# Step orders of TensorE, ScalarE and VectorE in an eight-core ViT tower kernel

## The edit

Ten lists of step names are changed, and nothing else. In the middle turn TensorE takes half of the next image's embedding (`e.embed0`) ahead of the second group of scores (`a.s1`), `m.turn2` before the other half and `m.l0` before the third group of scores, and `m.spread` before `m.x1`. ScalarE takes `m.l0` before `a.s1`, `m.spread` before `e.qk`, and `m.combine` (which waits for GpSimd's subtraction) between `m.x0` and `m.x1` where it stood after `e.v`. VectorE takes `m.norm2` right after `a.s0`, `m.x0` before `a.weigh1` and `m.x1` before `e.k`. In the first turn `e.q2` and `a.w0` change places on TensorE, as do the spreads and `a.weigh0` on VectorE, and ScalarE takes `a.v` and `e.qk` earlier. In the last turn `a.w1` goes behind `m.dturn`, `a.proj` ahead of `m.x1` and `m.x3` behind `z.turn2`, with corresponding moves on the other two engines. The numbers of filler matmuls stay as they are.

```diff
--- before.py
+++ after.py
@@ -944,32 +944,31 @@
 
 
 
-        PE_ORDER = ["a.s0", "a.v", "n.x3", "a.s1", "e.embed0", "e.embed1", "m.turn2", "a.s2", "m.l0", "m.l1", "m.l2",
+        PE_ORDER = ["a.s0", "a.v", "n.x3", "e.embed0", "a.s1", "m.turn2", "e.embed1", "m.l0", "a.s2", "m.l1", "m.l2",
                     "a.p0", "e.turn1", "m.l3", "e.q0", "e.q1", "e.q2", "a.p1", "m.dturn", "a.w0", "a.p2", "m.tokmax",
-                    "m.x0", "a.w1", "m.x1", "m.spread", "a.proj", "m.x2"]
-        ACT_ORDER = ["a.s0", "m.turn2", "a.s1", "m.l0", "m.l1", "m.l2", "a.p0", "e.turn1", "m.l3", "a.s2", "a.p1",
-                     "m.dturn", "a.p2", "e.qk", "m.spread", "m.x0", "m.x1", "m.x2", "e.v", "m.combine", "m.x3"]
-        DVE_ORDER = ["a.s0", "n.x3", "a.s1", "m.norm2", "e.embed", "a.s2", "e.norm1", "m.slot0", "m.slot1", "m.shift1",
-                     "m.slot2", "m.shift2", "e.spread0", "e.spread1", "m.tokpart", "a.weigh0", "m.tokmax", "a.weigh1",
-                     "m.x0", "e.k", "a.proj", "m.x1", "m.x2"]
+                    "m.x0", "a.w1", "m.spread", "m.x1", "a.proj", "m.x2"]
+        ACT_ORDER = ["a.s0", "m.turn2", "m.l0", "a.s1", "m.l1", "m.l2", "a.p0", "e.turn1", "m.l3", "a.s2", "a.p1",
+                     "m.dturn", "a.p2", "m.spread", "e.qk", "m.x0", "m.combine", "m.x1", "m.x2", "e.v", "m.x3"]
+        DVE_ORDER = ["a.s0", "m.norm2", "n.x3", "a.s1", "e.embed", "a.s2", "e.norm1", "m.slot0", "m.slot1",
+                     "m.shift1", "m.slot2", "m.shift2", "e.spread0", "e.spread1", "m.tokpart", "a.weigh0", "m.tokmax",
+                     "m.x0", "a.weigh1", "m.x1", "e.k", "a.proj", "m.x2"]
         PE_EARLY = ["e.turn1", "e.q0", "e.q1", "e.q2"]
         ACT_EARLY = ["e.turn1", "e.squares", "e.qk"]
         DVE_EARLY = ["e.embed", "e.norm1", "e.spread0", "e.spread1", "e.squares", "e.k"]
         PE_FIRST = ["e.embed0", "e.embed1", "a.s0", "a.v", "a.s1", "a.s2", "a.p0", "e.turn1", "a.p1", "e.q0", "e.q1",
-                    "a.w0", "e.q2", "a.p2", "a.w1", "a.proj"]
-        ACT_FIRST = ["a.s0", "a.s1", "a.p0", "a.v", "e.turn1", "a.p1", "a.s2", "a.p2", "e.qk", "e.v"]
-        DVE_FIRST = ["e.embed", "a.s0", "a.s1", "a.s2", "e.norm1", "e.phi", "a.weigh0", "e.spread0", "e.spread1",
+                    "e.q2", "a.w0", "a.p2", "a.w1", "a.proj"]
+        ACT_FIRST = ["a.s0", "a.v", "a.s1", "a.p0", "e.turn1", "a.p1", "a.s2", "e.qk", "a.p2", "e.v"]
+        DVE_FIRST = ["e.embed", "a.s0", "a.s1", "a.s2", "e.norm1", "e.phi", "e.spread0", "e.spread1", "a.weigh0",
                      "a.weigh1", "e.k", "a.proj"]
-        PE_LAST = ["a.s0", "a.v", "n.x3", "a.s1", "m.turn2", "a.s2", "m.l0", "a.p0", "m.l1", "a.p1", "m.l2",
-                   "m.l3", "a.p2", "a.w0", "a.w1", "m.dturn", "m.x0", "m.x1", "a.proj", "m.x2", "m.x3", "z.turn2",
-                   "z.l0", "z.l1", "m.tokmax", "z.d0", "z.l2", "z.x0", "z.d1", "m.spread", "z.l3", "z.x1", "z.d2",
-                   "z.d3", "z.x2"]
-        ACT_LAST = ["a.s0", "m.turn2", "a.s1", "m.l0", "a.p0", "a.s2", "m.l1", "a.p1",
-                    "m.l2", "m.l3", "a.p2", "m.dturn", "m.x0", "m.x1", "m.x2", "z.turn2", "m.x3", "z.l0", "z.l1",
-                    "z.d0", "z.l2", "z.x0", "z.d1", "m.spread", "z.l3", "z.x1", "z.d2", "z.d3", "z.x2", "z.x3"]
-        DVE_LAST = ["a.s0", "n.x3", "m.norm2", "a.s1", "a.s2", "m.slot0", "m.slot1", "m.shift1", "m.slot2",
-                    "m.shift2", "a.weigh0", "a.weigh1", "m.x0", "m.x1", "a.proj", "m.x2", "z.norm2", "m.x3",
-                    "m.tokpart", "z.c0", "z.c1", "m.tokmax", "z.c2", "z.x0", "z.c3", "z.x1"]
+        PE_LAST = ["a.s0", "a.v", "n.x3", "a.s1", "m.turn2", "a.s2", "m.l0", "a.p0", "m.l1", "a.p1", "m.l2", "m.l3",
+                   "a.p2", "a.w0", "m.dturn", "a.w1", "m.x0", "a.proj", "m.x1", "m.x2", "m.tokmax", "z.turn2", "m.x3",
+                   "z.l0", "z.l1", "m.spread", "z.d0", "z.l2", "z.x0", "z.d1", "z.l3", "z.d2", "z.x1", "z.d3", "z.x2"]
+        ACT_LAST = ["a.s0", "m.turn2", "a.s1", "m.l0", "a.p0", "a.s2", "m.l1", "m.l2", "a.p1", "m.l3", "a.p2",
+                    "m.dturn", "m.x0", "m.x1", "z.turn2", "m.x2", "z.l0", "m.x3", "z.d0", "z.l1", "z.l2", "z.x0",
+                    "m.spread", "z.d1", "z.l3", "z.d2", "z.d3", "z.x1", "z.x2", "z.x3"]
+        DVE_LAST = ["a.s0", "n.x3", "m.norm2", "a.s1", "a.s2", "m.slot0", "m.slot1", "m.slot2", "m.shift2",
+                    "m.shift1", "a.weigh0", "a.weigh1", "m.tokpart", "m.x0", "a.proj", "m.x1", "z.norm2", "m.x2",
+                    "m.x3", "m.tokmax", "z.c0", "z.c1", "z.x0", "z.c2", "z.c3", "z.x1"]
 
         FILLED = {"m.turn2": 2, "a.s2": 3, "m.l0": 5}
```

## The computation

```python
h = patch_embed(x) ; h = concat(cls_tok, h)                 # 198 tokens x 192
h = h + attention(layernorm(h))                             # 12 heads, causal, softmax
# soft mixture of experts: 64 experts, 16 slots each
logits = einsum('bmd,npd->bmnp', layernorm(h), phi_n)
D = softmax(logits, axis=1)                                 # over tokens: dispatch
C = softmax(logits.reshape(b, m, n*p), axis=-1)             # over slots: combine
Xs = einsum('bmd,bmnp->bnpd', x, D)
Ys = gelu(layernorm(Xs) @ w1 + b1) @ w2 + b2
h = h + einsum('bsd,bms->bmd', Ys, C)
```

## Baseline

| what | value |
|---|---|
| time, median of 3 runs | 482.64 us |
| profiled execution, span of the slowest core | 481.3 us |
| TensorE (PE) busy | 458.9 us (95%) |
| VectorE (DVE) busy | 334.8 us (70%) |
| ScalarE (ACT) busy | 233.4 us (49%) |
| PE busy in 200 to 210 us, in middle turns | 10.00 of 10.00 us |
| DVE busy in 200 to 210 us | 9.21 of 10.00 us |
| PE busy in 50 to 60 us, in the first middle turn | 8.92 of 10.00 us |
| PE busy in 250 to 260 us, in the last turn | 8.68 of 10.00 us |
| PE busy in 260 to 270 us, in the last turn | 8.62 of 10.00 us |
| granted TensorE clock over the turns | 1.00 of full speed |

### Profiler output for the unedited kernel

The page is one execution under the profiler, slowest core; times in us unless marked ns, Lnnn a source line. Parts: engine busy times, 40 slices in busy tenths (PEclk is TensorE's granted clock), DMA queues, the critical chain, the costliest instruction groups (busy, mean ns, idle before and its releaser), DMA issues.

```text
span 481.3 us, 10117 instructions; the slowest of 8 cores (476.4 to 481.3 us)
## 1 busy us (share of the span) xinstructions
PE 458.9 (95%) x3914; PEld 431.7 (90%) x3914; DVE 334.8 (70%) x883; ACT 233.4 (49%) x584; POOL 92.3 (19%) x110
## 2 busy tenths in 40 slices
PE   7899899999999999999998889899999997999997
PEld 7788899989999899899998869799999996999996
DVE  2696979888889798887955588765786656345221
ACT  1355576766847867587694454333433431433000
POOL 1250215104141051231510141401102102000000
PEclk9999999999999999999999999999999998999999
DMA  8610001805405032030198439999999999982011
GB/s 199 188 51 3 1 1 49 231 4 142 143 24 164 1 96 89 18 118 1 50 252 257 147 72 314 310 294 296 285 273 288 282 325 278 245 204 55 25 40 37
DMA packets 20615, 70.43 MB, mean 146 GB/s; under 512 B 2456, under 2 KB 13576, under 8 KB 16376
## 3 DMA queue, kind: packets, MB, share of 16 engines
q1 hardware_dynamic: 19320, 68.57, 50.3%
q10 hardware_dynamic: 1248, 1.22, 1.1%
HBM read 51.08 MB, written 6.08 MB: 119 GB/s over the span
## 4 chain that ended last, share of the span: by engine, by line
PE 62%; DMA 14%; DVE 12%; issue 5%; ACT 4%; POOL 2%; SPq 0%; DVEq 0%; ACTq 0%; POOLq 0%
DMA ein<-ys 12%; PE ps L1413 9%; PE ps L752 8%; PE ps L1319 7%; PE ps L813 7%; PE ps L1287 5%; PE ps L416 4%; PE ps L494 4%; PE ps L530 3%; PE ps L1300 3%; PE ps L787 2%; DMA posb<-in_pos 2%; PE ps L515 2%; PE ps L457 2%; ACT S L571 2%
## 5 line engine op out<-in xcount | busy, mean ns | idle before, releaser
L1331 ACT ACTIVATE hid<-ps,b1T 128x128 f32<-128x128 f32 x192 | 53.1, 375 | 89.4 <-PE ps L1319 47.6
L1319 PE MATMUL ps<-wbuf,hid 128*128 128x192 f32 x384 | 65.4, 327 | 0.8 <-DVE ys L1379 0.8
L571 ACT ACTIVATE S<-S,mn 99x99 f32<-99x99 f32 x192 | 61.8, 409 | 8.8 <-DVE mn L667 8.8
L1319 PEld LDWEIGHTS ps<-wbuf,hid 128*128 128x128 f32 x384 | 62.0, 190 | 1.2 <-issue 1.0
L1287 PE MATMUL ps<-xs,wbuf 128*128 128x128 f32 x384 | 50.6, 282 | 2.1 <-issue 2.1
L1287 PEld LDWEIGHTS ps<-xs,wbuf 128*128 128x128 f32 x384 | 46.5, 194 | 4.7 <-issue 2.6
L1132 POOL TENSOR_TENSOR Td<-LT,tok_bc 128x396 f32<-128x396 f32 x32 | 33.5, 1077 | 89.1 <-ACT tok_bc L833 89.1
L1368 DVE TENSOR_SCALAR xs<-ps,gT,bT 128x128 f32<-128x128 f32 x96 | 32.1, 402 | 25.9 <-PE ps L1269 25.9
L813 PE MATMUL ps<-xn,E 99*128 99x193 f32 x256 | 47.7, 329 | 1.9 <-ACT E L847 1.2
L752 PE MATMUL ps<-xn2T,phiT 96*128 96x198 f32 x256 | 47.0, 334 | 1.3 <-ACT xn2T L538 0.6
L752 PEld LDWEIGHTS ps<-xn2T,phiT 96*128 96x128 f32 x256 | 42.4, 190 | 2.7 <-ACT xn2T L538 2.3
(11 more groups left out here) (127 smaller groups left out, 788.8 us busy)
## 6 DMA issues: line engine op xcount, KB each, us to landing
wbuf<-in_w SPq DMA_DIRECT2D x32, 1152.0 KB, 15.1
ein<-xs SPq DMA_DIRECT2D x32, 192.0 KB, 2.9
combine_scratch<-Td SPq DMA_DIRECT2D x6, 792.0 KB, 5.1
ein<-ys SPq DMA_DIRECT2D x24, 193.0 KB, 15.9
wbuf<-in_xT SPq DMA_DIRECT2D x7, 594.0 KB, 8.9
wbuf<-combine_scratch SPq DMA_DIRECT2D x4, 792.0 KB, 17.9
LT<-combine_scratch SPq DMA_DIRECT2D x2, 792.0 KB, 20.4
cys<-ys SPq DMA_DIRECT2D x8, 193.0 KB, 12.9
```

What stands on the lines that cost most here:

```text
L571: p = act.activation(s, s, ACT.Exp, bias=mn[:, t, n:n + 1], scale=-1.0)
L1319: mm = pe.matmul(ps[:, out_bank(p), u * EMB:(u + 1) * EMB], hid[p % 2][:, u, c, :], ew2[p % NW][:, u, c, :], start=(c == 0), stop=(c == HC ...
L1331: g = act.activation(hid[p % 2][:, u, m, :], ps[:, hidden_bank(p, u), m * 128:(m + 1) * 128], ACT.Gelu, bias=b1T[:, m, 2 * p + u:2 * p + u ...
```

## A guess before measuring

TensorE was taken to bound the kernel where the change acts; middle turns +2.5, first middle turn -0.9 and last turn -1.4 us gave +0.2 us on 482.64 us, so 482.8 us, range 480.0 to 486.0 us.

## Timing with the edit

Change in run time: +0.48%.

The changed kernel takes 485.47 us (median of 14 runs, 484.58 to 488.31) against 483.65 us for the kernel before (14 runs): ratio 1.0048, 95% interval 1.0024 to 1.0071. On 484 us that is 2.3 us slower, between 1.2 and 3.4. The medians themselves lie 1.8 us apart, inside this interval. It is a small loss, and it is what is left of a larger loss in the middle turns and a gain in the last one.

What follows compares the result with a forecast made beforehand.

Steps and rivals of the forecast that it cites:

- middle term: Five middle turns: late scores on VectorE and the combine's wait on ScalarE, together 0.5 us each, +2.5 us.
- TensorE bounds the kernel; only waits can shrink or grow.: Where the change acts, TensorE idles visibly only 0.23 us per middle turn; all matmuls remain, nothing is removed.
- Middle turns, embedding half ahead of the second scores: 0.1 to 0.4 us more per turn.: VectorE gets the second scores 2.07 us later and wins this back only in part: 0.1 to 0.4 us per turn.
- The combine exponential may hold up the fourth dispatch and the value copy, 0 to 0.4 us.: ScalarE, middle turns: combine before the second dispatch rows waits for GpSimd's 4.30 us, possibly delaying both, 0 to 0.4 us.
- the sum: All terms, middle turns, first middle turn and last turn: +2.5 - 0.9 - 1.4 = +0.2 us on 482.64 us.
- First middle turn: -0.9 us.: The early embedding half fills the 0.91 us wait for the masked scores: about -0.9 us.
- First turn: 0.: No end moves in the first turn, since the third probabilities still gate it: 0.
- Last turn: -1.4 us.: Second weighing fills the 1.21 us dispatch-exponentials wait, projection starts before second dispatch: 1.2 us plus a little behind it.
- The strongest way to the other side: Middle turns: VectorE's idle pieces absorb the late scores, the 0.23 us wait vanishes in five turns; 479.1 us.

## Afterwards

### Why the prediction was right or wrong

The main cause of the measured outcome is ScalarE's combine exponential in the middle turns. The change put it between the rows of the first and of the second dispatch, and there it waits 2.99 us for GpSimd's subtraction of 4.77 us, so that the rows come late and TensorE's fourth dispatch waits for them. With this one step moved back the period of a middle turn fell from 32.26 to 31.65 us, 3 us over five turns, and the kernel went from 1.0048 times the time before to 0.9970 times.

The second cause is worth 0.38 us per turn: the early start of GpSimd's subtraction together with the early reciprocal of the second dispatch on VectorE. With either of them moved back besides the combine, the period is 31.27 or 31.28 us, and the kernel is faster than before (0.9936 and 0.9960 times).

The total was forecast as no large difference, +0.2 us, and 2.3 us were measured (1.2 to 3.4), inside the range of 480.0 to 486.0 us. Its parts were right only in part. The middle turns cost 4.75 us where 2.5 us were forecast, and this 2.25 us is about what the total lacks; the parts outside them added up to about the forecast. Inside the middle term two misses partly cancelled each other, which was luck: a cost was put on the early embedding that it did not have, and the cost at the first scores was not seen.

- "TensorE bounds the kernel; only waits can shrink or grow." Right. TensorE's work is the same 3914 matmuls, and every difference in the period is a wait, with its restart, or a gap.
- "Middle turns, embedding half ahead of the second scores: 0.1 to 0.4 us more per turn." Wrong. With the combine and the spread of the token maxima moved back and this order kept, the period is 31.27 us against 31.31 us. VectorE does get the second scores late, and the wait at the shifted transposes grows from 0.23 to 0.40 us, as argued; but the new order also closes gaps of TensorE's own between the first scores and the first probabilities (12.93 us against 13.14 us), above all the 0.18 us by which the logits came late behind the third scores. The step looked for costs on VectorE and not for the gain on TensorE in the same turn.
- "The combine exponential may hold up the fourth dispatch and the value copy, 0 to 0.4 us." The mechanism was right for the fourth dispatch, and the term was mis-sized: it measured 0.61 us per turn. The value copy came late too, but the embedding behind it shows no wait. The wait of the fourth dispatch in the row is 0.34 us; the rest is the lost overlap of 0.16 us with the values' matmuls and 0.11 us in the slower first matmuls after the stop.
- Missing from the sum: 0.38 us per turn at the first scores. The change puts the second dispatch's reciprocal in front of VectorE's query step and starts GpSimd earlier. The query step then takes 1.49 us where it took 0.82, the residual ends late, and the scores wait 0.31 us for the bank that it frees. The sum names neither move, and the cost is there only when both are made. With the combine and that reciprocal alone moved back the wait vanished and the period was 31.28 us.
- So the middle term was forecast as +2.5 us (0.5 us in five turns) and was 0.95 us in each, 4.75 us. In addition, the way from turn 6's shifted transposes to the last turn's, in part still in the middle lists, grew by 0.72 us with the middle lists alone changed (30.36 to 31.08 us), and by 0.38 us in the changed kernel (30.74 us), since its last lists win a part back.
- "First middle turn: -0.9 us." From its first scores to its shifted transposes it went from 19.73 us (47.61 to 67.34) to 19.08 us (47.41 to 66.49): -0.65 us. The wait of 0.91 us for the masked scores is gone, but a new one of 0.67 us for ScalarE's value copy stands ahead of the embedding, so that filling the wait gains only about 0.25 us. The rest comes from what the sum did not name, above all a wait of 0.32 us for VectorE's second norm, which now is done early.
- "First turn: 0." Right: 23.40 us from its first scores to those of the next turn, in both kernels (24.21 to 47.61, 24.01 to 47.41). In both TensorE waits 0.33 us for ScalarE's third probabilities, as the step said.
- "Last turn: -1.4 us." Near in size, with a part mis-placed. With the first and last lists alone changed the traces show 1.23 us less from turn 6's shifted transposes up to the last image's dispatch (46.35 and 45.12 us), and the time of the kernel is 2.3 us less (0.8 to 3.9). The weighing did go into the wait for the dispatch exponentials, which fell from 1.21 to 0.57 us. But up to the first dispatch the way is only 0.35 us shorter, where nearly all of the gain was expected, and the other 0.88 us are gained behind it.
- "The strongest way to the other side is that VectorE's idle pieces absorb the late scores and the 0.23 us wait vanishes", with 479.1 us, 3.5 us less than before. The wait did not vanish, it grew to 0.40 us. With the combine and the reciprocal moved back the kernel took 479.57 us, but the kernel before took 482.37 us beside it: by the ratio 1.9 us less (0.5 to 3.3). That is no more than the first and last lists gain alone (2.3 us, 0.8 to 3.9), so no run shows a gain by the new middle order that is clear of the noise. What the change lost in the middle turns it lost by steps that have nothing to do with the embedding.

### What to carry to other kernels

Before a step is moved up in an engine's order, ask when its input is ready, not what it costs: the combine takes 1.52 us, but in front of the rows it made them wait 2.99 us more for GpSimd. ScalarE is busy for only 49% of the time, and still the step was harmless at the end of a turn and cost 0.61 us in front of the rows. Two moves can also cost only together, so it pays to take them back in pairs and one by one. And where one engine is busy without a gap, measure a change by the period of the turn: it repeats here to 0.02 us, on all eight cores, while the time of the whole scatters by several us, so that two opposite effects, here of nearly 5 and of about 2.5 us, can look like almost none.

### What the runs showed of the hardware

A wait of TensorE costs more than the idle time that its row shows. The row of the fourth dispatch shows 0.34 us, and without this wait the period is 0.61 us shorter; for the 0.31 us of the first scores it is 0.38 us. Matmuls that do not wait start 0.16 us before the end given for their predecessors, and here the first eight after the stop took 1.58 us instead of 1.47. (The ends of matmuls in the profile are modelled; the starts, 1.39 and 1.89 us behind those of the values, show the same 0.50 us.) The Trainium skill, "TensorE: Matmul & The Clock Gate", section "Step-by-step: what each phase is for", says that the drain of one matmul overlaps the filling of the next when they come back to back; the trace agrees, with 0.16 us of overlap without the wait and none with it.

VectorE's query step, with two inputs in SBUF, and GpSimd's subtractions take turns, one whole instruction each. The query step takes 0.82 us when GpSimd starts 0.2 us before its end. Issued 0.10 us after a subtraction of GpSimd began, it took 1.49 us and ended 0.68 us after the next subtraction's start; issued 0.20 us before the end of one that had begun 0.72 us earlier, it took 0.88 us and again ended 0.68 us after the next one's start. A subtraction takes 0.95 or 0.96 us by itself and 1.49 us when VectorE comes in first, so that four took 4.30 us with one such meeting and 4.77 us with two. The Trainium skill, "SBUF — State Buffer", section "SBUF: two separate sides", says that such operations of VectorE and those of GpSimd take a shared pair of ports as an exclusive lock, held for a whole instruction. The trace agrees: in both cases the query step ends 0.68 us after the point where GpSimd's instruction gives way to the next.

Where the last turn ends, some of the time goes into the clock, before the change too. With the first and last lists alone changed TensorE stands idle for 2.83 us ahead of the first experts on the profiled core, where it was 0.86 us before. Busy time and granted clock of that kernel in stretches of 2 us (PE, PEld, DVE, ACT, POOL, PEclk, DMA share, GB/s):

```profile
278.00:280.00 2.00, 0.00 (x0) 0.00 (x0) 1.96 (x15) 0.00 (x0) 1.45 (x3) 1.00 0.36 98
280.00:282.00 2.00, 1.53 (x8) 1.56 (x9) 1.84 (x8) 0.73 (x2) 1.11 (x2) 0.77 0.00 0
282.00:284.00 2.00, 2.00 (x10) 2.00 (x9) 0.35 (x2) 0.42 (x2) 0.00 (x0) 0.50 0.36 98
284.00:286.00 2.00, 2.00 (x20) 1.83 (x21) 0.27 (x1) 1.80 (x4) 0.00 (x0) 0.87 0.21 45
286.00:288.00 2.00, 1.56 (x23) 1.28 (x20) 2.00 (x8) 1.47 (x6) 0.00 (x0) 1.00 0.44 123
```

Behind the idle stretch the granted clock falls to 0.50, the 1.2 GHz of its two levels, and it is 1.00, 2.4 GHz, in the whole of the stretch from 286 us on. The eight matmuls of the last dispatch took 2.52 us there instead of 1.48. The changed kernel shows the same: an idle wait of 3.23 us and then 0.50 at 288 to 290 us.

The profiled core of the kernel before was granted 1.00 throughout this part, but five of its eight cores were not. Core 1, which had been idle for 0.72 and for 0.65 us just before:

```profile
266.00:268.00 2.00, 2.00 (x8) 2.00 (x7) 0.29 (x1) 0.14 (x1) 0.00 (x0) 0.50 0.30 82
```

From turn 6's shifted transposes to the third pair of experts the three cores of the kernel before without such a stretch took 65.25 us and the five with one 66.44 to 66.66 us. With the first and last lists alone changed three cores without it took 63.26 to 64.40 us and five with it 64.63 to 66.28 us. So the low clock goes with about 1.2 us more before and up to 3.0 us more with the new last turn, and whether a core meets it differs between cores of one execution: the profiled core of the kernel before had the same idle pieces as core 1, 0.73 and 0.65 us, and kept 1.00. This is seen in the traces only; no run tried to keep the clock up there.
